# At most two output scatters under way: a wait on GpSimd in the second mixture of a fused attention and mixture-of-experts kernel

## The edit

GpSimd waits, before it issues the output scatter of tile n, until the scatter of tile n-2 has landed. All else stays.

```diff
 XRING, YRING, XSEMS = 20, 8, 6
+UNDER_WAY = 2
 DEEP = 4
...
                 for n in range(TILES1):
+                    if n >= UNDER_WAY:
+                        pool.wait_ge(M1.y_out[(n - UNDER_WAY) % YRING], 16 * ((n - UNDER_WAY) // YRING + 1))
                     pool.wait_ge(M1.y_evac, n + 1)
                     nc.gpsimd.indirect_dma_start(
```

## The computation

```python
x = x + _L0_xattn_ref(_layernorm(x), ctx_768, mask_BxS_bk0, ...)
x = x + _L0_ffn_ref(_layernorm(x), ...)                # 8 experts, top 2
x = x + _L1_xattn_ref(_layernorm(x), ctx_768, ...)
x = x + _L1_ffn_ref(_layernorm(x), ...)                # 16 experts, top 1

def _L1_ffn_ref(hidden_states, w_router, gate_up_proj, down_proj, w_gate, w_up, w_down):
    x = hidden_states.reshape(-1, h)
    logits = x @ w_router.T
    _, top_idx = jax.lax.top_k(logits, 1)
    mask = one_hot(top_idx, 16).sum(axis=1)
    masked_inputs = (sigmoid(logits) * mask).T[:, :, None] * x[None]
    gate, up = split(einsum('eth,ehf->etf', masked_inputs, gate_up_proj), 2)
    expert_out = einsum('etf,efh->eth', up * silu(gate), down_proj)
    shared = silu(x @ w_gate.T) * (x @ w_up.T) @ w_down.T
    return shared + expert_out.sum(axis=0)
```

## The kernel as it stood

| | |
|---|---|
| median of 3 runs | 841.71 us |
| profiled execution | 841.04 us, span 839.4 us |
| second mixture: first row load (L750) starts | 761.5 us |
| first and last sum of a tile (L2705) start | 769.4 and 834.2 us |
| GpSimd busy, 790 to 810 us | 12.84 us of 20.00 |
| SyncE's row load (L750), issue to landing | 2.0 / 2.3 / 2.7 us (min / median / max) |

### One profiled run, no edit

The page is one execution under the profiler, slowest core; times in us unless marked ns, Lnnn a source line. Parts: engine busy times, 40 slices in busy tenths (PEclk is TensorE's granted clock), DMA queues, the critical chain, the costliest instruction groups (busy, mean ns, idle before and its releaser), DMA issues.

```text
span 839.4 us, 31470 instructions
## 1 busy us (share of the span) xinstructions
PE 805.0 (96%) x11905; PEld 701.9 (84%) x11905; DVE 609.5 (73%) x1729; ACT 555.8 (66%) x1221; POOL 474.9 (57%) x575
## 2 busy tenths in 40 slices
PE   8999998899899979999999999999999999998997
PEld 3666665676799969999999999999999999996997
DVE  7888888867466578987777777777777767653754
ACT  4898887766677767776656575666666664225774
POOL 6333444668245377767565656566574534673666
PEclk9999999999899999999999999999999999999999
DMA  6444665628344324324652101010110000345441
GB/s 168 136 126 135 205 204 157 187 80 302 93 132 142 105 71 124 121 77 141 213 161 111 34 18 34 21 31 24 29 34 12 22 3 2 107 145 162 132 130 33
DMA packets 84148, 87.37 MB, mean 104 GB/s; under 512 B 15057, under 2 KB 70552, under 8 KB 83234
## 3 DMA queue, kind: packets, MB, share of 16 engines
q1 hardware_dynamic: 74946, 68.11, 27.1%
q0 software_dynamic: 8256, 17.01, 6.5%
q10 hardware_dynamic: 800, 0.24, 0.1%
HBM read 43.13 MB, written 40.44 MB: 100 GB/s over the span
## 4 chain that ended last, share of the span: by engine, by line
PE 80%; DVE 8%; issue 5%; POOL 3%; DMA 2%; ACT 2%; SPq 0%; POOLq 0%; DVEq 0%; ACTq 0%
PE of L1386 8%; PE sf L1340 8%; PE jf L1261 7%; PE sf L1302 4%; PE sf L1569 4%; PE mf L1288 4%; PE sf L1581 4%; PE jf L1270 4%; DVE cmx L2027 3%; PE sf L1652 3%; PE sf L1270 3%; PE of L1099 2%; PE sf L1052 2%; PE mf L1367 2%; PE jf L1265 2%
## 5 line engine op out<-in xcount | busy, mean ns | idle before, releaser
L901 POOL TENSOR_TENSOR pl<-pT,ph 128x512 bf16<-128x512 f32 x128 | 146.3, 1166 | 105.5 <-DVE ph L2298 99.7
L2304 DVE TENSOR_REDUCE cmxb<-mf 128x8 bf16<-128x1024 f32 x64 | 78.2, 1222 | 44.0 <-PE mf L1367 44.0
L820 POOL DMA_INDIRECT buf<-gu,slots x64 | 63.8, 997 | 64.2 <-PE of L1188 14.8
L1840 ACT ACTIVATE pT<-sf 128x1024 f32<-128x1024 f32 x64 | 66.6, 1041 | 23.3 <-PE sf L1350 23.3
L2027 DVE TENSOR_REDUCE cmx<-mf 128x8 bf16<-128x1024 f32 x64 | 78.1, 1220 | 5.1 <-PE mf L1080 3.9
L890 POOL DMA_INDIRECT gb<-eo,slots x64 | 65.9, 1030 | 19.0 <-issue 18.2
L1340 PE MATMUL sf<-qTs,kTs 64*128 64x128 f32 x1024 | 74.4, 285 | 1.0 <-ACT pT L1840 1.0
L1722 ACT ACTIVATE pTf<-sf 128x1024 f32<-128x1024 f32 x64 | 62.6, 1020 | 11.8 <-PE sf L1059 11.4
L1340 PEld LDWEIGHTS sf<-qTs,kTs 64*128 64x128 f32 x1024 | 62.1, 187 | 6.4 <-issue 1.5
L990 POOL DMA_INDIRECT out<-rows x47 | 46.2, 983 | 31.5 <-issue 18.7
L1261 PE MATMUL jf<-wo,oT 128*128 128x128 f32 x496 | 62.9, 280 | 0.0
(11 more groups left out here) (365 smaller groups left out, 2690.1 us busy)
## 6 DMA issues: line engine op xcount, KB each, us to landing
buf<-zero SPq DMA_DIRECT2D x12, 516.0 KB, 7.4
rows<-buf SPq DMA_DIRECT2D x47, 129.0 KB, 2.3
buf<-zero SPq DMA_DIRECT2D x22, 256.0 KB, 3.8
eo<-zero SPq DMA_DIRECT2D x22, 256.0 KB
ctxT<-in_ctxP SPq DMA_DIRECT2D x24, 192.0 KB, 3.0
rows<-buf SPq DMA_DIRECT2D x71, 64.0 KB, 2.0
gu<-in_gu SPq DMA_DIRECT2D x4, 1024.0 KB, 6.7
kept<-kTs SPq DMA_DIRECT2D x6, 512.0 KB, 3.8
```

The costliest lines, as they stand in the source:

```text
L820: nc.gpsimd.indirect_dma_start(out=buf0[:, :], out_offset=bass.IndirectOffsetOnAxis(ap=slots0[:, k, b:b + 1], axis=0), in_=xna0[:, b, :], ...
L901: nc.gpsimd.tensor_tensor(pl[h][:, :, c, :], pT[h][:, :, c, :], ph[h][:, :, c, :], ALU.subtract)\
L1840: nc.scalar.activation(pT[h][:, :, :, :].rearrange("p r c n -> p r (c n)"), S1, ACT.Exp, scale=D1 ** -0.5)\
L2304: nc.vector.reduce_max(cmx1[b % 2][:, :].rearrange("p (r k) -> p r k", r=2)[:, :, 4 * h:4 * h + 4], M1p[:, :, :].rearrange("p r (c k) -> p ...
```

## A guess before measuring

The prediction had TensorE setting the pace before, and scatter n starting 2.4 + 0.79 = 3.19 us after n-2 with the change. 23 pairs gave +7.3 us, less some tenths at the end: +7, 848.7 us, range 845.0 to 852.0.

## On the chip

The edit cost 1.8% of the run time.

The change made the kernel slower: 856.55 us (median of 9 runs, 852.91 to 858.65) against 840.73 us (median of 10), ratio 1.0181 with a 95% interval of 1.0158 to 1.0204. That is +15.8 us where +7 were forecast, and outside the forecast range of 845.0 to 852.0.

A forecast was written before the change was run, and what follows sets the result against it.

The forecast's parts named there:

- What bounds the stage: Stage of the change: TensorE sets the pace at 1.45 us a tile, GpSimd near its own limit at 1.28 us.
- The 0.78 us behind a landing: GpSimd, before each scatter: the scatter follows the sequencer's MOVE 0.79 us late, which a wait on a landing can't hide.
- neither way to no change: Between scatters: 0.79 us overlaps the landing, or the recorded landing is late against the semaphore; 841.7 us stays, chance 0.12.
- The landing: Output scatters: each lands a median 2.4 us after its start (2.1 to 4.1).
- each of 23 pairs: Scatters 0 to 46: 23 x 3.19 = 73.4 us from first to last start instead of 66.1, +7.3 us.

## Review

### Why the prediction was wrong: a right mechanism with a mis-sized landing

**The main cause of the outcome.** With at most two scatters under way, GpSimd's scatters form a chain of their own: start, landing (the last update of the scatter's semaphore, which says that all of it has arrived), 0.78 us until the next but one can start. This chain is longer than the time in which TensorE delivers the tiles, and it ends the program. From the first to the last scatter the profiled execution grew from 66.1 to 79.6 us, 3.46 us for each two tiles instead of 2.87. With three allowed under way the kernel took 840.87 us (ratio 1.0013 to the kernel before), with one 929.4 us, so it is the allowed number that costs, and the added wait instructions by themselves are free.

**What bounds the stage.** The prediction said TensorE at 1.45 us a tile, with GpSimd near its limit at 1.28 us. That held for the kernel before. With the change TensorE no longer sets the end: with 12 instead of 8 buffers for finished tiles the last one was summed 5.9 us earlier, at 836.9 us, and the kernel still took 855.62 us, as the change had made it (856.55).

**The 0.78 us behind a landing.** The prediction took 0.79 us between the release of GpSimd's sequencer and the start of the scatter from the first scatter of the trace, and said that a wait on a landing can't hide it. The chain after the change shows 0.78 us behind most landings, with the sequencer's MOVE 0.02 us after the last update of the semaphore. So neither way to no change that the prediction named holds: the 0.78 us do not overlap the landing, and the recorded landing is not late against the semaphore. This step was right, and without it the forecast would have been no change, since 2.4 us alone fit into two tiles. The page "DMA: Bandwidth & Descriptors" of the Trainium skill, section "Anatomy of one DMA — SWDGE (gpsimd) path", puts the sequencer's dispatch at about 50 ns within a fixed cost of about 2.0 us; here an indirect scatter took 0.78 us from the release to its start and 2.1 us from its start to the landing in the best case, 2.9 us together, and the measurement decides.

**The landing: this is the step that failed.** The prediction put each of 23 pairs at 2.4 + 0.79 = 3.19 us, 73.4 us in all. Measured were 79.6 us, 6.2 more. 2.4 us is the median of a lopsided list, and it was used as if every landing took it. In the trace before, the mean was 2.62 us and the longest 4.1 us, and the view of the scatters had shown that maximum beside the median. A median is enough for a typical scatter; a chain adds up all of them. With one scatter allowed under way the mean shows by itself: 154.7 us over 46 steps, 3.36 us each, where 2.4 us would have made 146 us. In the changed kernel the mean was 2.50 us, and 23 pairs of 2.50 + 0.782 make 75.5 us: that is 2.1 of the 6.2 us.

**How late landings add up.** The larger part of the same miss, 2.8 us, is that the prediction's 23 equal pairs leave out how uneven landings act on each other: a late landing in one of the two chains delays the other chain too. In the changed kernel the scatter that started at 793.66 us held the second one behind it back until 798.04 us, 4.38 us later; the scatter between came 1.29 us after the first and had to wait for nothing, but the next one could only follow at 799.33 us, behind the late one on the same engine. So each late landing moves both of the interleaved chains, and with nothing slack behind it (3.1 us usual against 2.9 available) it is never made up. The two rules, 1.29 us between scatters and 0.78 us behind the landing of the last but one, give 78.3 us with the landings that the trace after shows, and 81.9 us with those of the trace before. That second number needed only the trace before: it is 15.8 us over 66.1. That it equals the +15.8 us of the medians is partly chance, since the trace after has 13.5 of its 15.6 us in this stretch, and 2.1 us ahead of the first scatter, where the change does nothing.

**A pause that became visible.** Before scatter 25 GpSimd's sequencer stands 1.25 us longer than usual in both kernels. Before the change GpSimd catches up, at 1.29 us a tile against 1.45; after it the pause stays, and it is nearly all of the rest, 78.3 + 1.3 = 79.6 us. It stands at the same scatter in the three traces with one scatter under way (2.03 us behind the landing instead of 0.78), so it belongs to this place of the program and not to chance. What it is remains open.

**The range.** From 848.7 us up to 852.0 there were 3.3 us, 0.14 us a pair, less than what lies between the median and the mean of the landings in the trace before (0.2 us); the time of 856.55 us lies 4.55 us above the range.

**Where late landings come from** is shown only as a coincidence. With one scatter at a time, a scatter that met a 16 KB instruction load of TensorE took 4.2 us, the next one without a load 2.7 us, and a row load of SyncE beside them 3.7 and 2.2 us. In the eight traces of this study a load began 0.5 to 1.8 us into a scatter 35 times (a span chosen after the fact), each with a landing of 2.96 us or more; but 22 of the 57 such landings had no load in that span. The page "DMA: Bandwidth & Descriptors" of the Trainium skill, section "Why a DMA increments its semaphore by 16 and not by 1", says that each of the 16 engines adds its own one when its part has landed; the trace agrees, with 16 updates to a landing: of the slow scatter fifteen came 2.3 to 2.6 us after its start and the last at 4.2 us. But twice as many instruction loads (12 instead of 6) made no more late landings over 3.4 us and no longer kernel: 928.33 against 931.16 us. Half of the loads had missed the scatters, and those that met one cost it less. Hence the loads are a likely cause of many late landings, not a proven one; the time of the change rests on the landings as they are, whatever delays them.

### What to carry to other kernels

A limit on the number of scatters under way was free here where (number) x (time of a tile) exceeded the usual landing plus 0.8 us of GpSimd's sequencer, with something to spare for the late ones: 3 x 1.45 = 4.35 us was enough, 2 x 1.45 = 2.9 us was not. When a change puts a transfer on a chain, do not cost it with the median of its landings, and where two chains are interleaved not with the mean alone, which still fell 2.8 us short here: put the landings in one by one from the trace if they can be had. And look how far the engine can run ahead after a late one: a chain with 0.16 us a tile to spare heals, one that is over its pace keeps every delay.

### What the runs showed of the hardware

- From the release of GpSimd's sequencer to the start of an indirect scatter: 0.78 us in most cases (41 of 46 steps with one scatter under way; at most 2.03); 0.30 us between two scatters if the sequencer could work ahead.
- A scatter of 128 rows of 512 bytes lands 2.1 to 2.5 us after its start as a rule, and 3.0 to 4.4 us in up to a fifth of the cases; the last six, which write hardly a byte and have no row loads beside them, land in 2.1 us.
- TensorE's instructions come in loads of 16 KB that hold a DMA queue for 0.9 to 1.6 us, every eighth tile here. The page "Runtime: NRT & Kernel Launch" of the Trainium skill, section "Instruction fetch mechanics", states blocks of 16 KB and calls the cost mostly hidden; the trace agrees on the size, and TensorE's own work shows no gap. What these loads coincide with is a delay of other engines' transfers, 1.5 us in the case above of 4.2 against 2.7 us.
- With 112 fulfilled waits (about 55 instructions) behind each row load of SyncE, the loads followed each other at 3.75 to 4.18 us instead of 0.37 to 0.48: some 0.06 us for each wait instruction, though the profile gives one 17 or 28 ns.
